# Attention with rotary parts and a top-2 expert FFN: the lower parts of queries and keys formed by an identity product on PE and a copy on ACT, and the opening of the last FFN re-ordered

### Which function is being tuned?

```python
def reference(x, ...):
    x = x + gated_linear_attention(layernorm(x))     # first attention
    x = x + ffn_top3_of_64_experts(layernorm(x))     # first FFN
    x = x + L1_attn(layernorm(x))                    # the attention of the change
    x = x + L1_ffn(layernorm(x))                     # the last FFN
    return x

def L1_attn(x):                        # 16 heads of 8 features, 32 rotary features
    c_kv = x @ W_kv_down
    k_rope = rotary(c_kv @ W_k_rope)   # shared by the heads
    q_rope = rotary(x @ W_q_rope)
    k, v, q = heads(c_kv @ W_k_up), heads(c_kv @ W_v_up), heads(x @ W_q)
    scores = (q @ k.T + q_rope @ k_rope.T) / sqrt(8 + 32)   # causal, float32
    return (softmax(masked(scores)) @ v) @ W_o

def L1_ffn(x):                         # each token uses 2 of 8 experts
    weights, ids = top_k(x @ Wr.T, 2)
    val, gate = split(x @ W1[e].T)
    y = (val * silu(gate)) @ W2[e].T
    return sum_over_chosen_experts(softmax(weights) * y)
```

### What does the change do?

Instead of DVE's subtraction, PE multiplies the upper part by a negative identity matrix (`nident`) into the PSUM bank that still holds the product, and ACT copies what is left as the lower part. The product of the values moves from the start of slot 4 to its later part, and its copy on ACT from slot 4 to slot 5. In the last FFN, ACT evaluates one Silu ahead of its first copies, and DVE computes the destinations of the first three tiles before it divides the last attention values. GpSimd sends out the rows of group 5 two to a slot instead of one.

```diff
--- before.py
+++ after.py
@@ -272,6 +272,7 @@
         wk_sb1, wv_sb1, wrope_sb = (wf[:, i * P:(i + 1) * P] for i in range(3))
         rope_sb = sb("rope", [P, T])
         identb = sb("identb", [P, P], BF16)
+        nident = sb("nident", [P, P], F32R)
         ones8 = sb("ones8", [P, E1])
         maskq = sb("maskq", [P, 2, P], BF16)
         scratch = sb("scratch", [P, 2, 3 * P], BF16)
@@ -392,6 +393,7 @@
         s_acT, s_ydp, s_yd = (sem(n) for n in "s_acT s_ydp s_yd".split())
         s_choice, choice_from = s_w, 32 * NROUND
         s_scaled, ended = s_cross, NG
+        s_less, less_from = s_beta, NG
         s_zero = sem("s_zero")
         zero_end = 16 * (8 + NG + 1)
 
@@ -687,8 +689,12 @@
                     pool.wait_ge(s_place, grp.g + 1)
                 scatter_rows(grp.par, t, k)
 
-            def scattered(n):
-                return lambda grp: routed(grp, n // K1, n % K1), NOW + 2
+            def scattered(i):
+                def stage(grp):
+                    early = grp.g == READY
+                    for n in range(2 * i, min(2 * i + 2, GT * K1)) if early else (i,):
+                        routed(grp, n // K1, n % K1)
+                return stage, NOW + 2
 
             pool.wait_ge(s_zero, zero_end)
             slots_of = []
@@ -882,6 +888,10 @@
                 act.wait_ge((s_q1p, s_kp)[side], grp.g + 1)
                 act.activation(qkh[:, side], projection(grp.g, 2 * side)[:], ACT.Copy).then_inc((s_qh, s_kh)[side], 1)
 
+            def lower(grp, side):
+                act.wait_ge(s_less, less_from + 2 * grp.g + side + 1)
+                act.activation(qkl[:, side], projection(grp.g, 2 * side)[:], ACT.Copy).then_inc((s_ql, s_kl)[side], 1)
+
             def values_in(grp):
                 act.wait_ge(s_v1p, grp.g + 1)
                 act.activation(V1[:, grp.par, :, :, 0:HD], projection(grp.g, 3)[:].rearrange("p (t h d) -> p t h d", t=GT, h=NH), ACT.Copy).then_inc(s_v1, 1)
@@ -927,8 +937,9 @@
                 return lambda grp: shift_rows(grp, i)
 
             own, late = NOW - 1, NOW + 1
-            early_on = {1: [(lambda grp: upper(grp, 0), own)], 3: [(lambda grp: upper(grp, 1), own)], 4: [(values_in, own), (spread_rope, own)]}
-            late_on = {0: [(lambda grp: combined_norm(grp) if at_second(grp.g) else None, own), (norm1_in, own)], 1: [(attended_in, late)],
+            early_on = {1: [(lambda grp: upper(grp, 0), own)], 3: [(lambda grp: upper(grp, 1), own)], 4: [(lambda grp: lower(grp, 1), own), (spread_rope, own)],
+                        5: [(values_in, own)]}
+            late_on = {0: [(lambda grp: combined_norm(grp) if at_second(grp.g) else None, own), (norm1_in, own)], 1: [(lambda grp: lower(grp, 0), own), (attended_in, late)],
                        3: [(rope_upper, own)], 5: [(router_in, late)], 7: [(lambda grp: None if at_second(grp.g) else combined_norm(grp), 1)]}
             slots_of = []
             for i in range(ND):
@@ -956,6 +967,7 @@
 
             among = {0: attended_in, 7: router_in}
 
+            act.activation(sg[:, 1, 0:1], ident[:, 0:1], ACT.Silu)
             raw_out(last, ND - 1)
             d_in(0, 0)
             d_in(1, 1)
@@ -1228,6 +1240,7 @@
             def constants():
                 dve.memset(ones8[:], 1.0)
                 dve.tensor_copy(identb[:], ident)
+                dve.tensor_scalar(nident[:], ident, -1.0, None, ALU.mult)
                 for h in range(2):
                     dve.tensor_scalar(maskq[:, h], cst[:, 128:256], MASKED * (1 - h), None, ALU.mult)
                 link(dve.tensor_tensor(Y[:, 0], cst[:, 128:256], ident, ALU.add))
@@ -1335,10 +1348,6 @@
                 dve.tensor_tensor(RR[2 * DR:3 * DR, 0], bank[3][0:DR, :], RR[0:DR, 0].bitcast(F32), ALU.subtract)
                 dve.tensor_tensor(RR[0:DR, 1], bank[3][2 * DR:3 * DR, :], RR[2 * DR:3 * DR, 1].bitcast(F32), ALU.subtract).then_inc(s_rl, 1)
 
-            def lower(grp, side):
-                dve.wait_ge((s_qh, s_kh)[side], grp.g + 1)
-                dve.tensor_tensor(qkl[:, side], projection(grp.g, 2 * side)[:], qkh[:, side].bitcast(F32), ALU.subtract).then_inc((s_ql, s_kl)[side], 1)
-
             def spread_rope(grp):
                 if at_first(grp.g):
                     dve.wait_ge(s_rl, 1)
@@ -1513,7 +1522,7 @@
             def unless_second(stage):
                 return lambda grp: None if at_second(grp.g) else stage(grp)
 
-            amid = {0: [(first_tiles, NOW)], 5: [(early_list, NOW)], 1: [(lambda grp: lower(grp, 0), own)], 2: [(rotate, own)], 3: [(lambda grp: lower(grp, 1), own)], 4: [(rope_lower, own), (spread_rope, own)],
+            amid = {0: [(first_tiles, NOW)], 5: [(early_list, NOW)], 2: [(rotate, own)], 4: [(rope_lower, own), (spread_rope, own)],
                     6: [(early_names, NOW), (unless_second(combined_moments), 1)], 7: [(count1, late)]}
             behind = {0: [choices(0)], 1: [choices(1)], 2: [(output_sums, late)], 3: [(output_moments, late)], 4: [(output_norm, late)],
                       5: [choices(2), (unless_second(combined_sums), 1)], 6: [(choose1, late)], 7: [(place1, late)]}
@@ -1563,9 +1572,9 @@
 
             among = {1: output_sums, 2: output_moments, 5: output_norm, 8: choose1, 9: count1, 10: place1, 11: tiles_left, 12: places_left,
                      13: late_list, 14: late_names}
-            divide(last, ND // 2 - 1)
             for t in range(AHEAD + 1):
                 d_dest(t)
+            divide(last, ND // 2 - 1)
             d_act(0, 0)
             d_act(1, 1)
             for t in range(ND1):
@@ -1876,6 +1885,11 @@
                     pe.wait_ge(s_rt, grp.g + 1)
                 pe.matmul(projection(grp.g, 2)[:], wk_sb1, xaT[:], start=True, stop=True).then_inc(s_kp, 1)
 
+            def less_upper(grp, side):
+                pe.wait_ge((s_qh, s_kh)[side], grp.g + 1)
+                pe.matmul(projection(grp.g, 2 * side)[:], nident[:], qkh[:, side], start=False, stop=True, skip_group_check=True
+                          ).then_inc(s_less, 1)
+
             def rope_sum(grp):
                 if after(grp.g, 2):
                     pe.wait_ge(s_x3, grp.g - 1)
@@ -2018,16 +2032,17 @@
             def turned(i):
                 return lambda grp: turn_values(grp, (i - 3) // 2 % (ND // 2)), NOW if i >= 3 else late
 
-            early_on = {1: [(own_q, own)], 2: [(rope_in, own)], 3: [(own_k, own)], 4: [(own_v, own)]}
-            late_on = {0: [(norm1_in, own)], 1: [(attended_in, late)], 2: [(output1, late)], 3: [(rope_sum, own)], 5: [(router_in, late)],
+            early_on = {1: [(own_q, own)], 2: [(rope_in, own)], 3: [(own_k, own)]}
+            mid_on = {1: [(lambda grp: less_upper(grp, 0), own)], 3: [(lambda grp: less_upper(grp, 1), own)]}
+            late_on = {0: [(norm1_in, own)], 1: [(attended_in, late)], 2: [(output1, late)], 3: [(rope_sum, own)], 4: [(own_v, own)], 5: [(router_in, late)],
                        6: [(logits1, late)], 7: [(earlier1, late)]}
             slots_of = []
             for i in range(ND):
                 slots_of += [on(i, 0, scores, 0), on(i, 2, max_scores, 1)]
                 if i % 2:
                     slots_of.append(turned(i))
-                slots_of += early_on.get(i, []) + [on(i, 0, scores, 1), on(i, 2, max_scores, 2), back(i), on(i, 2, max_scores, 3),
-                                                   on(i, 0, scores, 2)] + late_on.get(i, [])
+                slots_of += early_on.get(i, []) + [on(i, 0, scores, 1), on(i, 2, max_scores, 2), back(i), on(i, 2, max_scores, 3)]
+                slots_of += mid_on.get(i, []) + [on(i, 0, scores, 2)] + late_on.get(i, [])
                 slots_of += [on(i, 0, scores, 3), on(i, 3, max_scores, 0), on(i, 2, turn_maxima)]
             steps(slots_of, leave=1)
             last = Group(NG // 2 - 1, 1, 0)
```

### What does the profiler show before the change?

How to read it: one execution, slowest core, us unless ns; L and a number is a source line. 1 busy time by engine, 2 the same in 40 slices (tenths; PEclk the granted TensorE clock), 3 DMA queues, 4 the chain that set the end, 5 groups by cost and what they waited for, 6 DMA issues and landing times.

```text
span 844.4 us, 19697 instructions
## 1 busy us (share of the span) xinstructions
PE 724.4 (86%) x6132; PEld 498.1 (59%) x6132; DVE 613.7 (73%) x2732; ACT 410.4 (49%) x989; POOL 307.2 (36%) x411
## 2 busy tenths in 40 slices
PE   5889999787999948688989898989898879999970
PEld 2556666553555524566767676767676756666650
DVE  4469999865766654776888888888878756755546
ACT  3456666533222234355555555556555454455544
POOL 1445565433776520000021212222121236676550
PEclk9799999979999978699999999999999999999995
DMA  9999811110699934248674848473737112232219
GB/s 201 321 407 405 309 52 52 50 51 19 237 401 402 355 99 145 89 135 263 199 206 144 218 134 217 137 203 123 201 127 204 47 37 79 79 96 82 76 48 298
DMA packets 84537, 146.73 MB, mean 174 GB/s; under 512 B 9787, under 2 KB 41540, under 8 KB 84184
## 3 DMA queue, kind: packets, MB, share of 16 engines
q1 hardware_dynamic: 76920, 132.45, 49.3%
q0 software_dynamic: 6368, 12.54, 4.5%
q10 hardware_dynamic: 1152, 0.52, 0.2%
HBM read 72.36 MB, written 51.12 MB: 146 GB/s over the span
## 4 chain that ended last, share of the span: by engine, by line
PE 56%; DVE 26%; ACT 6%; issue 6%; DMA 4%; POOL 2%; SPq 0%; POOLq 0%; DVEq 0%; ACTq 0%
PE banks L2045 6%; PE banks L1907 6%; PE bank L1815 4%; PE banks L1797 4%; PE bank L2059 3%; PE bank L1947 3%; DVE sb_scratch L1358 3%; PE bank L1932 2%; DVE sb_st L1009 2%; PE bank L1665 2%; PE bank L1934 2%; DVE sb_QK L1084 2%; PE bank L1933 2%; DVE sb_scratch L1356 2%; PE bank L2051 2%
## 5 line engine op out<-in xcount | busy, mean ns | idle before, releaser
L906 ACT ACTIVATE sb_PT<-bank 128x384 f32<-128x384 f32 x256 | 122.5, 492 | 114.3 <-PE bank L1934 107.0
L1907 PE MATMUL banks<-sb_S 120*128 120x256 f32 x512 | 128.2, 334 | 13.3 <-DVE sb_mx L1358 11.9
L1356 DVE CUSTOM_DVE_ANT_0 sb_scratch<-banks,sb_maskq 128x128 bf16<-128x128 f32 x256 | 74.0, 289 | 47.8 <-PE banks L1907 38.4
L1358 DVE CUSTOM_DVE_ANT_0 sb_scratch<-banks,sb_maskq 128x256 bf16<-128x256 f32 x256 | 107.4, 420 | 0.0
L1932 PE MATMUL bank<-sb_S 122*128 122x256 f32 x256 | 97.6, 381 | 7.6 <-DMA sb_S<-sb_mT 4.2
L1907 PEld LDWEIGHTS banks<-sb_S 120*128 120x128 f32 x512 | 81.9, 201 | 31.0 <-issue 15.3
L680 POOL DMA_INDIRECT rows_in<-sb_xg,sb_srow x64 | 63.2, 987 | 76.8 <-DVEq L1448 58.9
L709 POOL DMA_INDIRECT rows_out<-sb_yd,sb_dest x71 | 69.0, 972 | 35.7 <-DVE sb_dest L1561 22.4
L605 POOL TENSOR_TENSOR sb_rs<-sb_ve,sb_mhalf 128x4 f32<-128x4 f32 x32 | 33.3, 1041 | 129.3 <-DVE sb_ve L1021 129.3
L2045 PE MATMUL banks<-sb_w1d,sb_xdT 128*128 x142 | 73.4, 598 | 1.6 <-issue 0.9
L1934 PE MATMUL bank<-sb_maskk,sb_identb 128*128 128x256 bf16 x256 | 74.0, 289 | 0.0
(11 more groups left out here) (325 smaller groups left out, 1737.2 us busy)
## 6 DMA issues: line engine op xcount, KB each, us to landing
sb_S<-sb_RR SPq DMA_DIRECT2D x56, 384.0 KB
rows_in<-sb_zrow SPq DMA_DIRECT2D x8, 2080.0 KB
sb_w1r<-w SPq DMA_DIRECT2D x32, 512.0 KB, 5.8
sb_w2r<-w SPq DMA_DIRECT2D x32, 512.0 KB, 7.6
sb_S<-parts SPq DMA_DIRECT2D x128, 96.0 KB
parts<-sb_qkh SPq DMA_DIRECT2D x32, 256.0 KB, 2.4
rows_out<-sb_zblock SPq DMA_DIRECT2D x8, 768.0 KB
sb_R<-rows_out SPq DMA_DIRECT2D x7, 768.0 KB, 7.4
```

Source lines behind the costliest of these rows:

```text
L906: act.activation(PT[:, i % 2, n, :], bank[4 + n % 2][:, P:512], ACT.Exp, scale=SCORE_SCALE).then_inc(s_exp, 1)
L1356: dve.tensor_tensor_reduce(spare[:, 0:P], own[:, P:2 * P], maskq[:, 0], 1.0, MASKED, ALU.add, ALU.max, accum_out=m[:, n // GB, n % GB, 0:1])
L1358: dve.tensor_tensor_reduce(spare[:, P:], own[:, 2 * P:], maskq[:].rearrange("p a b -> p (a b)"), 1.0, MASKED, ALU.add, ALU.max, accum_out= ...
L1907: last = pe.matmul(bank[b][:, c * 2 * P:(c + 1) * 2 * P], SQ[0:KM, 2 * r + h, n0:n0 + P], keys, start=(c == 0), stop=(c == 1), skip_group_ ...
```

### How long did it take before?

| what | value |
|---|---|
| timed, median of 3 | 853.24 us |
| profiled execution, and its span | 846.16 us, 844.4 us |
| PE, PEld busy in the span | 724.4, 498.1 us |
| DVE, ACT, POOL busy in the span | 613.7, 410.4, 307.2 us |
| in 565 to 610 us (attention): PE, DVE, ACT busy of 45 us | 40.77, 39.14, 25.84 us |
| lower parts on DVE (L1340) | 16 of 0.69 us |
| copies out of a PSUM bank of 512 columns on ACT | 0.60 us each |
| load of the function table for Silu on ACT | 1.28 us, at 693.16 us |

### What happened to the run time?

The edit cost 2.8% of the run time.

The change made the kernel slower. Four timed runs gave a median of 873.08 us (870.57 to 875.36) against 851.82 us (848.67 to 855.13) for the kernel before on the same chip. The recorded ratio of the two kernels is 1.028, with a 95% interval of 1.0236 to 1.0324; the two medians by themselves stand at 1.025. The median grew by 21.3 us. The two profiled executions stand further apart (846.16 and 875.36 us, spans 844.4 and 873.5 us): the one before is faster than the four timed runs of its kernel here, the one after is the slowest of its four, so the traces show more than the medians do.

A forecast was written before the change was run, and what follows sets the result against it. The prediction took PE to lead a steady attention group where the lower parts are formed. It summed 853.2 + 3.8 - 0.5, less some absorbed in waits at the edges, to 855.8 us, range 850.5 to 860.0.

The forecast's parts named there:

- PE leads in the slots where the lower parts are formed: Steady attention group, about 440 to 455 us: waits stay on PE, so the 1.38 us DVE loses are off the path.
- The added products cost 0.24 us each and 3.8 us in all: Attention groups on PE: two added 512-column products per group, 8 groups, 0.24 us each, 3.8 us in all.
- They were also to wait for nothing: Added products on PE: the upper part is copied well before PE comes to them, so they should not wait.
- The values' product slides into a stretch where PE would wait for DVE: Attention group on PE: the moved values' product fills a stretch of waiting for DVE and costs nothing.
- The new copy of the keys takes the place of the values' copy, and ACT has room: Attention group on ACT: room for two more copies; the keys' lower copy replaces the values' copy at 459.02 us.
- The strongest way to slower: Attention: keys' lower part about 5 us later, refill 2.6 us later, 1 us per group, 863 us; chance of slower 0.28.
- The opening of the last FFN gains 0.5 us: Last FFN: earlier destinations and early table load together were to gain about 0.5 us.
- Both steps: Last FFN: fifth tile's 0.41 us wait goes; 1.28 us table load exceeds idle 1.06 us, delaying copies about 0.4 us.

### Why was the prediction wrong?

The prediction was 855.8 us in a range of 850.5 to 860.0 us, no change within half a per cent; measured were 873.08 us, slower by a ratio of 1.028.

The main cause is the moment at which the keys' lower part is ready. In the changed kernel ACT copies it one slot later than DVE had subtracted it, behind the three rotary copies. The split parts must be written to DRAM before any score row of the next group is refilled from there. So the refill starts 2.7 us after its other input, the rotary rows, instead of 0.06 us, and PE waits for it: 16.2 us between 385 and 660 us instead of 0.2 us. When ACT made this one copy ahead of the rotary copies, with all other work of the change in place, the kernel took 851.32 us beside 848.49 us for the kernel before (ratio 1.0025). When the kernel before got the lateness alone, with DVE's subtraction moved one slot later, the values' product and copy moved as in the change and no work added, it took 867.41 us (ratio 1.021).

Point by point:

- *PE leads in the slots where the lower parts are formed, so the DVE time that is saved gains nothing.* Right. With the refill on time (the copy moved up), DVE's saved 1.4 us per group turned into waiting: 35.4 us of waits for PE's maxima products in 275 us, against 25.5 us before, 1.6 us more per group of 44 us. With only the queries' part taken from DVE it was 30.2 us.
- *The added products cost 0.24 us each and 3.8 us in all.* The size of one was right (0.23 us in the chain). The sum can't be confirmed: the kernel with the copy moved up was 0.25% slower, with an interval of -0.1% to 0.6%, which holds both zero and 3.8 us. They were also to wait for nothing: between 385 and 660 us none waits, but in the first group both wait 0.69 us for ACT's copy of the upper part.
- *The values' product slides into a stretch where PE would wait for DVE, and costs nothing.* Right in the sum, as a swap. In one group of the kernel with the keys' copy moved up, PE's wait for DVE fell from 1.02 to 0.16 us, and its wait for an exponential of ACT, which the values' product had filled before, rose from 0.28 to 1.17 us.
- *The new copy of the keys takes the place of the values' copy, and ACT has room.* This is the step that failed. It counted ACT's time and took the place for free: the sum has no term for it. The copy of the values can wait (with the keys' copy moved up it came at 463.78 us, in the kernel before at 459.02 us, and no loss shows); the copy of the keys heads a chain of a write, its landing and a refill, each of them waited for. In its place the runs showed a refill 2.7 us late and PE waiting 16.2 us for it.
- *The strongest way to slower: the refill starts 2.6 us later, and half of that is slack.* Right in mechanism and in the delay (2.7 us), wrong in the slack and so in the price: 1 us per group was said (half of 2.6 us would leave 1.3 us), 3.4 us came in the trace. PE waits 16.2 us for the refill in the 5.8 periods of 47.2 us that fit into 275 us, 2.8 us per group. There are about three waits per group (18 in 5.8), of up to 1.9 us: the slack of the first refill was smaller than its delay, and the refills behind it in the same queue were late with it. The 2.8 us are not the added time as they stand, since other waits of PE shrank (for DVE's maxima from 6.2 to 0.7 us). What was added shows beside the kernel with the copy moved up, which has the same 2149 instructions of PE in six periods: 283.0 against 265.1 us, in which PE is idle 8.2 us longer and busy 9.7 us longer, at a mean granted clock of 0.96 instead of 1.00. In the kernel with the lateness alone the six periods have PE idle 13.6 us longer than in the kernel before and busy 0.4 us longer, at a clock of 1.00. The case had a chance of 0.28 and a time of 863 us, and its sum left out the start and the clock.
- *The start.* The prediction did not look at the first group, which has no attention beside it. From the first product of the queries to the keys' product of the next group it took 45.4 us instead of 41.6 us, 3.8 us more. With the one copy moved up it took 42.3 us, so 3.1 us of this go with that copy.
- *The opening of the last FFN gains 0.5 us.* No gain shows in the time: with the opening alone the kernel took 848.08 us beside 848.49 us (0.9956 to 1.0032, which also holds 0.5 us). Both steps came as forecast: ACT starts the copy of the raw values 1.42 us after its last exponential ends, instead of 1.06 us, and the fifth tile no longer waits.

Here is that opening after the change: the timeline with the table load, the Silu behind it, the copy that it delays, two products of the second tile, and the fifth tile's turn, which now waits for nothing:

```profile
718.89 0.49 ACT L916 ACTIVATE sb_PT<-bank 128x384 f32<-128x384 f32 x1 [0.40 <-PE bank L1948]
...
719.40 1.28 ACT L970 ACT_TABLE_LOAD   x1
...
720.70 0.20 ACT L970 ACTIVATE sb_sg<-sb_cst 128x1 f32<-128x1 f32 x1
720.80 0.58 ACT L920 ACTIVATE sb_raw<-bank 128x512 f32<-128x512 f32 x1
...
724.68 1.92 PE L2060 MATMUL banks<-sb_w1d,sb_xdT 128*128 x2
...
727.91 0.27 PE L2056 MATMUL banks<-sb_cst,sb_xd 128*128 128x128 f32 x1
```

From the last exponential to that turn it is 9.02 us (718.89 to 727.91), and 8.76 us before (690.07 to 698.83). But from 723 to 728 us the granted clock was 0.66, and the two products of 1.92 us took 1.02 us before, at 1.00. With the same opening, the kernel with the keys' lower part back on DVE kept the clock at 1.00 there and took 8.14 us (693.32 to 701.46), 0.6 us less than before, which is the forecast gain. In the other two kernels with this opening the clock fell in it too, and the stretch took 9.02 and 10.10 us; in the two traces with the old opening it stayed at 1.00. Whether the new order brings the clock down was not tested.

The Trainium skill, page "DMA: Bandwidth & Descriptors", section "Latency and other measured facts", says that a transfer's fixed cost of about 2 us is mainly the round trip that confirms the data in its target memory, and that HBM is the slowest target. The trace agrees in size: the write of the parts, 256 KB each, took 2.56 to 3.08 us to land in the chains of the kernel after, and no run separates the round trip from the moving of the bytes. Moving a copy only starts that time sooner.

### What carries over to other kernels?

When work moves to another engine, ask first what waits for its result and when that result will now be ready; spare time on the new engine says nothing about it. A value that heads a chain through memory belongs ahead of work in the same queue whose readers can wait: here the order of one copy was worth 2.5% of the kernel. And look at the first pass of a pipeline by itself, as its chain is another one: up to the first maxima it was 4.0 us longer in the changed kernel, and no longer in the kernel with the lateness alone, which lost 2.3 us in each later group.

### What did the runs show that was not expected?

In the kernel after, where the refill is late, PE's granted clock fell in places, with means of 0.77 to 0.92 in three stretches of 22 us; before the change it was 1.00 from 385 to 655 us. These stretches of the kernel after (start and end, length, busy us and instructions of PE, PEld, DVE, ACT and POOL, granted clock, DMA share, GB/s) show one:

```profile
478.00:484.60 6.60, 5.13 (x48) 3.96 (x48) 5.72 (x43) 2.87 (x7) 2.05 (x3) 1.00 0.91 228
484.60:488.80 4.20, 4.10 (x30) 3.35 (x30) 2.39 (x17) 0.98 (x2) 0.22 (x1) 0.59 0.57 157
488.80:493.00 4.20, 3.55 (x26) 2.59 (x23) 3.45 (x23) 2.55 (x8) 0.37 (x1) 1.00 0.68 183
```

PE had been busy 5.13 of 6.60 us with waits in between; then it ran 4.20 us at a mean of 0.59, most of it at the lower level of 1.2 GHz, and was back at 2.4 GHz after. In this trace the lower clock cost about as much as the longer waits: over six groups PE was busy 9.7 us and idle 8.2 us longer than in the kernel with the copy moved up. That the waits bring the clock down is not shown: the kernel in which only the lateness was added waited as long (16.4 us) and kept 1.00 there. So the clock is no necessary part of the loss.

The table load of Silu took 1.28 us, and the next instruction of ACT stood 0.02 us behind it. The Trainium skill, page "ScalarE: Activation LUTs", section "What ACT_TABLE_LOAD costs", gives 1283 ns for the load, which agrees, and 1380 ns more for a drain, which this trace does not show: the load starts 0.02 us after the last exponential ends.
